# A routed-expert kernel on one core: side copy and gate column move from VectorE to ScalarE, the weight split is reordered, two scatters may be in flight

## The chip, the core and the metric

The kernel runs on one core of a Trainium2 chip. The metric is device time of one execution in microseconds (us). Engines are named as in the profile: PE (TensorE), DVE (VectorE), ACT (ScalarE), POOL (GpSimd), SP (the queue that only issues DMAs here).

## What is computed

Two layers are applied to 2048 tokens of width 256, each a graph step followed by a mixture of experts:

```python
x = x + gnn0(layernorm(x), adj)          # dense 2048 x 2048 adjacency, two matmuls
x = x + moe0(layernorm(x))               # 16 experts, top 2, relu, hidden 1024, layernorm behind
x = x + gnn1(layernorm(x), adj)
x = x + moe1(layernorm(x))               # 8 experts, top 2, gelu, hidden 1024
# an expert e on its tokens:  y = act(x @ W1[e] + b1[e]) @ W2[e] + b2[e], weighted by the gate
```

The reference computes every expert on every token and weights with the sparse gates; the kernel computes an expert only on the tokens that chose it. All matmuls hold fp32 accuracy by a split: an operand is rounded to `hi`, the rest is `lo = x - hi`, and hi*hi, hi*lo and lo*hi are summed.

## The kernel before, in words

After the graph step of layer `l` the normalised token rows are scattered to a DRAM buffer `xs_d[l]`, sorted by expert and padded per expert to tiles of 128 rows. A row holds 256 values, the gates of the token and its number (the last 32 columns, the *side*). A table computed on the chip (`counts`, lines 1139 to 1169) tells for each tile its expert, whether the tile **opens** that expert (is its first), whether it is used, and its place in `xs_d`. Layer 0 has 40 used tiles, layer 1 has 36. The loop over tiles is the part that the diff touches. Every engine runs the same list of tiles with its own instructions; semaphores join them. There is no planner: the order on each engine is the order of its program. Tiles 0 to 3 are written out, then a loop does four tiles a turn, and tiles from 32 on are in a loop that looks whether they are used.

For tile t, in the order in which each engine has its work:

- **PE** (`tile`, `up`, `x_t`, `h_t`, `down`; lines 1721 to 1816): turns the rows of tile t+1 (L1740), multiplies the hidden rows of tile t-1 with W2 (`down`, 24 matmuls, L1759 to L1761), turns the hidden rows of tile t (`h_t`, L1748), multiplies tile t+1 with W1 (`up`, 12 matmuls, L1732 to L1734). `down` waits for `hTlo`, `up` for `xTlo` and the split of W1.
- **DVE** (`tile`, 1381): in layer 0 copies the gate column of tile t (`gate_col`, L1392); adds b1 to the hidden rows in two halves (`hrow`, L1398, reading PSUM); `x_lo` of tile t+1 (L1364) and, right behind it, the **side copy** `side<-xg` (L1366, 128x32 from SBUF to SBUF); if tile t opens an expert, the two halves of `w1lo = raw1 - w1hi` of the next expert (`split1_dyn`, L1358); `add_b2` of tile t-1 (L1376 or L1379); `hTlo` of tile t in two halves (L1412).
- **ACT** (`tile`, 906): the activation of the hidden rows (L915, in layer 0 with the gate as scale); `x_hi` of tile t+1 (L897); if t opens, the two halves of `w1hi` (L887); `hThi` in two halves (L929); the DMA that fetches the rows of tile t+3 (L883; it waits for the side of tile t+1); in layer 1 `weigh` of tile t-1 (L903, waits for DVE's `add_b2`); if t opens, the two halves of `w2hi` (L892).
- **POOL** (`tile`, 575): if tile t-1 opens, the two halves of `w2lo = raw2 - w2hi` (L570, 128x1024 each, all in SBUF); then `scatter` of tile t-1: it waits until the scatter before it has landed, copies the token numbers (L558), waits for the finished rows, and issues an indirect DMA that adds them to the output in DRAM (L562).
- **SP** (`load`, 353): loads W1 and b1 of the expert after next when `w1lo` is done, then W2 and b2 when `w2lo` is done. `raw1` and `raw2` have one buffer each, the split weights two.

The last scatter is waited for, then layer 1's graph step reads the sums (`y_all`).

Of the kernel before, what the change touches and what calls it, by code (L numbers as in the profile page):

```python
# [5 lines left out]
F32 = mybir.dt.float32  # L6
# [9 lines left out]
P = 128  # L16
# [4 lines left out]
def moe_gnn_kernel(nc, x, adj_cols, wgcn1, bgcn1, wgcn12, bgcn12, wg0, bg0, w1_0, b1_0, w2_0, b2_0, gamma, beta,  # L21
# [36 lines left out]
    with ctx:  # L58
# [30 lines left out]
        spare = lasting("spare", [P, 1], F32)  # L89
# [30 lines left out]
        tval = lasting("tval", [P, 3], F32)  # L120
        tcol = lasting("tcol", [P, 5], F32)
        table = lasting("table", [1, 3, TMAX], I32)
# [3 lines left out]
        gate_col = lasting("gate_col", [P, 2], F32)  # L126
# [299 lines left out]
        def _(pool):  # L426
# [121 lines left out]
            def expert_moves(l):  # L548
# [3 lines left out]
                def scatter(pair, odd):  # L552

                    t = 2 * pair + odd
                    if not isinstance(t, int) or t > 0:
                        pool.wait_ge(S(f"y_out{l}"), 16 * t)
                    pool.wait_ge(S(f"side{l}"), t + 1)
                    pool.tensor_copy(idx_use[:, odd:odd + 1], side[:, ds((t % XB) * SIDE + TOKEN - D, 1)]).then_inc(S(f"idx_s{l}"), 1)  # L558
                    pool.wait_ge(S(f"idx_s{l}"), t + 1)
                    pool.wait_ge(S(f"y_ready{l}"), t + 1)  # L560
                    step_apart(pool)
                    pool.indirect_dma_start(sum_d[l], bass.IndirectOffsetOnAxis(idx_use[:, odd:odd + 1], 0), y_sb[odd][:], None,  # L562
                                            bounds_check=N + P - 1, oob_is_err=True, compute_op=ALU.add).then_inc(S(f"y_out{l}"), 16)
# [49 lines left out]
                pool.wait_ge(S(f"y_out{l}"), 16 * (2 * pair + 2))  # L613
# [10 lines left out]
        def _(act):  # L624
# [249 lines left out]
            def experts(l, func):  # L874
# [20 lines left out]
                def x_hi(t, odd):  # L895
                    act.wait_ge(S(f"xt_done{l}"), t + 1)
                    act.activation(xThi[:], PS[:, XG_PS[odd], 0:KD * P].rearrange("p (k t) -> p k t", k=KD),  # L897
                                   ACT.Copy).then_inc(S(f"x_hi{l}"), 1)

# [6 lines left out]
                def tile(pair, odd, first=False, seen=None, ahead=False):  # L906

                    t = 2 * pair + odd
                    if first:
                        e = 0  # L910
                    else:
                        (e, opens), (e_before, _) = seen or (look(act, l, t), look(act, l, t - 1))
                    for b in range(HB):
                        act.wait_ge(S(f"h_biased{l}"), HB * t + b + 1)
                        act.activation(hrow[:, b * BANK:(b + 1) * BANK], hrow[:, b * BANK:(b + 1) * BANK],  # L915
                                       func, scale=gate_col[:, odd:odd + 1] if l == 0 else 1.0).then_inc(S(f"h_act{l}"), 1)
                    x_hi(t + 1, 1 - odd)
                    seen = (look(act, l, t + 1), (e, opens)) if ahead else None

                    if first:  # L920
                        for k in range(KD):
                            split1_dyn(0, k)
                    else:
                        with act.If(opens == 1):
                            for k in range(KD):
                                split1_dyn(e, k)
                    for b in range(HB):
                        act.wait_ge(S(f"ht_done{l}"), HB * t + b + 1)
                        act.activation(hThi[:, b * HCB:(b + 1) * HCB, :],  # L929
                                       PS[:, HT_PS[b], :].rearrange("p (c t) -> p c t", c=HCB),  # L930
                                       ACT.Copy).then_inc(S(f"h_hi{l}"), 1)
                    if first:
                        act.wait_ge(S(f"pad_rest{l}"), 16 * (E - 4))
                    fetch(*tile_at(pair, odd, 3))
                    if first:
                        for q in range(2):
# [60 lines left out]
        def _(dve):  # L997
# [141 lines left out]
            def counts(l):  # L1139
# [29 lines left out]
                dve.tensor_copy(table[:, :, 0:T], PS[0:1, bank, TABLE_AT:TABLE_AT + 3 * T].rearrange("p (a t) -> p a t", a=3)).then_inc(S("routed"), 1)  # L1169
# [183 lines left out]
            def experts(l):  # L1353
# [8 lines left out]
                def x_lo(t, odd):  # L1362
# [3 lines left out]
                    dve.tensor_copy(side[:, ds((t % XB) * SIDE, SIDE)], xg[odd][:, D:RW]).then_inc(S(f"side{l}"), 1)  # L1366

                def add_b2(pair, odd, e):
                    t = 2 * pair + odd
                    dve.wait_ge(S(f"y_done{l}"), t + 1)  # L1370
                    if not isinstance(t, int) or t > 1:
                        dve.wait_ge(S(f"y_out{l}"), 16 * (t - 1))
                    b2 = b2_bc[:, ds(e % 4, 1), :].rearrange("p a d -> p (a d)")
                    if l == 0:
                        dve.wait_ge(S("gate_col"), t + 1)
# [5 lines left out]
                def tile(pair, odd, first=False, second=False, seen=None, ahead=False):  # L1381
# [19 lines left out]
                    seen = (look(dve, l, t + 1), (e, opens)) if ahead else None  # L1401
                    if first:
                        for k in range(KD):
                            split1_dyn(0, k)
                    else:
                        with dve.If(opens == 1):
                            for k in range(KD):
                                split1_dyn(e, k)
                        add_b2(*tile_at(pair, odd, -1), e_before)
                    for b in range(HB):  # L1410
                        dve.wait_ge(S(f"h_hi{l}"), HB * t + b + 1)
                        dve.tensor_tensor(hTlo[:, b * HCB:(b + 1) * HCB, :],  # L1412
                                          PS[:, HT_PS[b], :].rearrange("p (c t) -> p c t", c=HCB),
                                          hThi[:, b * HCB:(b + 1) * HCB, :].bitcast(F32),
                                          ALU.subtract).then_inc(S(f"h_lo{l}"), 1)
# [38 lines left out]
        def _(pe):  # L1454
# [136 lines left out]
            def total(l):  # L1591
# [7 lines left out]
                for f in range(3):  # L1599
# [248 lines left out]
```

## Time and profile before

| | before |
|---|---|
| median of 3 runs | 1084.58 us (1084.34 to 1089.05) |
| the profiled execution, its own time | 1085.54 us |
| its span, first to last instruction | 1082.7 us |
| mean granted TensorE clock | 0.958 of full speed |
| PE busy in the span | 941.7 us (87%) |
| DVE, ACT, POOL busy | 684.8, 503.9, 392.7 us |
| layer 0's expert tiles | about 291 to 607 us |
| layer 1's expert tiles | about 799 to 1072 us |

A row of a timeline gives start in us from the span's start, duration in us, engine, line, operation, what it writes and reads, its shapes and how many instructions the row merges; the bracket is the idle time of the engine before it and what ended that. A row of waits gives total time, number and longest of a wait. PE's busy time overlaps, since matmuls are pipelined: the pace is read from starts.

### The profile page before, as it was taken

The page shows a single profiled execution, that of the slowest core. Times are in us where ns is not written, and L with a number is a line of the kernel's source. Part 1 is how long each engine was busy: PE and PEld are TensorE (multiplying, and loading weights), DVE is VectorE, ACT ScalarE, POOL GpSimd, SP SyncE. Part 2 cuts the span into 40 slices and gives each one's busy share as a digit, 9 for nine tenths or more (in the row PEclk, how much of TensorE's full clock was granted, in tenths as well). Part 3 has the DMA queues.
Part 4 walks back from the last instruction along what each step waited for, and adds up shares of the span by engine and source line. Part 5 has one row for each costly group of instructions (what it writes and reads, how often), then busy time and mean ns, then how long its engine had stood idle before and what let it go on. Part 6 is the DMA issues. An engine that isn't in the chain of part 4 may idle for free. (4 is left out here: it accounts for less than half of the span.)

```text
span 1082.7 us, 23072 instructions
## 1 busy us (share of the span) xinstructions
PE 941.7 (87%) x6112; PEld 829.4 (77%) x6113; DVE 684.8 (63%) x1471; ACT 503.9 (47%) x834; POOL 392.7 (36%) x360
## 2 busy tenths in 40 slices
PE   7899999988599988998998467999669999999994
PEld 6557789988488777887887356899658888888884
DVE  7734556788377765768665466578737656656642
ACT  5233544543065645555554145554425544554531
POOL 3110002266235554546343422246615334424421
PEclk9899999999699999999999798999889999999997
DMA  9800011322856775656465390512456535335221
GB/s 367 356 1 1 20 40 40 109 81 86 278 143 190 213 224 162 194 137 209 128 178 179 88 397 1 214 58 86 133 167 188 144 85 138 94 85 143 36 37 25
DMA packets 82892, 147.66 MB, mean 136 GB/s; under 512 B 7696, under 2 KB 66448, under 8 KB 78736
## 3 DMA queue, kind: packets, MB, share of 16 engines
q1 hardware_dynamic: 57008, 115.42, 30.4%
q0 software_dynamic: 14016, 19.41, 9.6%
q10 hardware_dynamic: 11808, 12.10, 3.9%
q8 instruction: 30, 0.49, 0.2%
q14 instruction: 30, 0.25, 0.1%
HBM read 119.21 MB, written 27.69 MB: 136 GB/s over the span
## 5 line engine op out<-in xcount | busy, mean ns | idle before, releaser
L1759 PE MATMUL PS<-w2hi,hThi 128*128 (+1 forms) x608 | 179.2, 295 | 26.7 <-DVE hTlo L1412 25.3
L1761 PE MATMUL PS<-w2hi,hTlo 128*128 (+1 forms) x608 | 172.6, 284 | 0.0
L1760 PE MATMUL PS<-w2lo,hThi 128*128 (+1 forms) x608 | 172.5, 284 | 0.0
L1759 PEld LDWEIGHTS PS<-w2hi,hThi 128*128 128x128 f32 x608 | 116.8, 192 | 36.6 <-issue 36.3
L1544 PE MATMUL PS<-Xhi,Uhi 128*128 128x256 f32 x512 | 131.4, 294 | 14.5 <-ACT Uhi L673 7.7
L1049 DVE TENSOR_TENSOR Ulo<-AT,Uhi 128x1024 fp32r<-128x1024 f32 x86 | 104.9, 1227 | 55.7 <-ACT Uhi L673 55.0
L1732 PE MATMUL PS<-w1hi,xThi 128*128 (+1 forms) x312 | 131.8, 422 | 4.8 <-DVE xTlo L1364 2.6
L570 POOL TENSOR_TENSOR w2lo<-raw,w2hi 128x1024 f32 (+1 forms) x44 | 113.2, 2794 | 45.9 <-issue 42.0
L1545 PE MATMUL PS<-Xlo,Uhi 128*128 128x256 f32 x512 | 126.5, 285 | 0.0
L1734 PE MATMUL PS<-w1hi,xTlo 128*128 (+1 forms) x312 | 124.6, 399 | 0.0
L1733 PE MATMUL PS<-w1lo,xThi 128*128 (+1 forms) x312 | 124.2, 398 | 0.0
L1398 DVE TENSOR_TENSOR hrow<-PS,b_bc 128x512 f32<-128x512 f32 x152 | 99.8, 683 | 36.8 <-PE PS L1734 26.5
L929 ACT ACTIVATE hThi<-PS 128x512 fp32r<-128x512 f32 x152 | 82.3, 593 | 78.9 <-PE PS L1748 78.9
L1760 PEld LDWEIGHTS PS<-w2lo,hThi 128*128 128x128 f32 x608 | 117.0, 192 | 0.0
L1761 PEld LDWEIGHTS PS<-w2hi,hTlo 128*128 128x128 f32 x608 | 117.0, 192 | 0.0
L1544 PEld LDWEIGHTS PS<-Xhi,Uhi 128*128 128x128 f32 x512 | 98.6, 193 | 17.5 <-issue 9.8
L453 POOL TENSOR_TENSOR powers<-to_pow,half 128x1 f32<-128x1 f32 (+2 forms) x46 | 52.0, 1131 | 144.1 <-DVE to_pow L1082 93.5
L1412 DVE TENSOR_TENSOR hTlo<-PS,hThi 128x512 fp32r<-128x512 f32 x152 | 97.4, 681 | 8.8 <-ACT hThi L929 8.8
L1364 DVE TENSOR_TENSOR xTlo<-PS,xThi 128x256 fp32r<-128x256 f32 x78 | 33.1, 425 | 108.3 <-ACT xThi L897 108.3
L673 ACT ACTIVATE Uhi<-AT 128x1024 fp32r<-128x1024 f32 x86 | 88.9, 1050 | 24.4 <-PE PS L1506 14.1
L1545 PEld LDWEIGHTS PS<-Xlo,Uhi 128*128 128x128 f32 x512 | 98.9, 193 | 0.1
L915 ACT ACTIVATE hrow<-hrow,gate_col 128x512 f32<-128x512 f32 x80 | 54.4, 718 | 94.7 <-DVE hrow L1398 94.5
(201 smaller groups left out, 1877.2 us busy)
## 6 DMA issues: line engine op xcount, KB each, us to landing
raw<-in_L_ffn_W_dram SPq DMA_DIRECT2D x48, 1024.0 KB, 5.9
AT<-in_adj_dram SPq DMA_DIRECT2D x32, 1024.0 KB, 14.6
b_bc<-in_L_ffn_b_dram SPq DMA_DIRECT2D x24, 512.0 KB, 4.6
xg<-xs_d ACTq DMA_DIRECT2D x82, 144.0 KB, 2.1
R<-in_x_dram SPq DMA_DIRECT2D x8, 512.0 KB, 4.6
xs_d<-dummy SPq DMA_DIRECT2D x26, 144.0 KB, 2.8
b_bc<-in_L_ffn_b_dram SPq DMA_DIRECT2D x24, 128.0 KB, 6.0
out_dram<-R SPq DMA_DIRECT2D x16, 128.0 KB, 1.7
```

The source lines that it names most:

```text
L570: pool.tensor_tensor(w2lo[:, slot_w, 4 * q:4 * q + 4, :].rearrange("p a c d -> p (a c) d"), raw2[:, 4 * q:4 * q + 4, :], w2hi[:, slot_w, 4 ...
L1049: dve.tensor_tensor(unit_dst(Ulo[n % 2][:], n), unit_src(n), unit_dst(Uhi[n % 2][:].bitcast(F32), n), ALU.subtract).then_inc(S("alo"), 1)
L1398: dve.tensor_tensor(hrow[:, b * BANK:(b + 1) * BANK], PS[:, H_PS[b], :], bias, ALU.add).then_inc(S(f"h_biased{l}"), 1)
L1412: dve.tensor_tensor(hTlo[:, b * HCB:(b + 1) * HCB, :], PS[:, HT_PS[b], :].rearrange("p (c t) -> p c t", c=HCB), hThi[:, b * HCB:(b + 1) * ...
L1544: pe.matmul(PS[:, o_bank(l, m), 0:D], hi, Xhi[:, j, :], start=(j == 0), stop=False)
L1545: ins = pe.matmul(PS[:, o_bank(l, m), 0:D], hi, Xlo[:, j, :], start=False, stop=False)
L1732: pe.matmul(PS[:, H_PS[b], :], xThi[:, k, :], hi, start=(k == 0), stop=False)
L1733: pe.matmul(PS[:, H_PS[b], :], xThi[:, k, :], lo, start=False, stop=False)
L1734: ins = pe.matmul(PS[:, H_PS[b], :], xTlo[:, k, :], hi, start=False, stop=(k == KD - 1))
L1759: pe.matmul(yp, hThi[:, k, :], hi, start=(k == 0), stop=False)
L1760: pe.matmul(yp, hThi[:, k, :], lo, start=False, stop=False)
L1761: ins = pe.matmul(yp, hTlo[:, k, :], hi, start=False, stop=(k == HC - 1))
```

## The change

- The side copy moves from DVE's `x_lo` to ACT, right behind `x_hi`. The gate column of layer 0 moves from the start of DVE's tile to the start of ACT's tile, with its two waits and a wait of ACT for its own copy.
- On ACT the first half of `w1hi` stays ahead of `hThi`; the second goes behind `hThi`, the fetch and `weigh`, ahead of `w2hi`. On DVE both halves of `w1lo` go from between `x_lo` and `add_b2` to behind `hTlo`, so they stand ahead of the next tile's b1 additions.
- `scatter` counts landings for even and odd tiles apart. It waits for the scatter two tiles back, and for the one just before only if tile t opens an expert (a fourth row of the table, read into a register on POOL).
- The table gets that row: two one-column DVE operations and one small matmul a layer; four small tiles share one allocation.

```diff
@@ scatter (POOL)
-                    if not isinstance(t, int) or t > 0:
-                        pool.wait_ge(S(f"y_out{l}"), 16 * t)
+                    if not isinstance(pair, int) or pair > 0:
+                        pool.wait_ge(S(f"y{odd}_out{l}"), 16 * pair)
                     pool.wait_ge(S(f"side{l}"), t + 1)
                     pool.tensor_copy(idx_use[:, odd:odd + 1], side[:, ds((t % XB) * SIDE + TOKEN - D, 1)]).then_inc(S(f"idx_s{l}"), 1)
                     pool.wait_ge(S(f"idx_s{l}"), t + 1)
+                    if not isinstance(t, int) or t > 2:
+                        other = pool.value_load(table[0:1, 3, ds(t, 1)], min_val=0, max_val=1)
+                        pool.wait_ge(S(f"y{1 - odd}_out{l}"), (pair - 1 + odd + other) * 16)
+                    elif t > 0:
+                        pool.wait_ge(S(f"y{1 - odd}_out{l}"), 16)
                     pool.wait_ge(S(f"y_ready{l}"), t + 1)
...
-                                            bounds_check=N + P - 1, oob_is_err=True, compute_op=ALU.add).then_inc(S(f"y_out{l}"), 16)
+                                            bounds_check=N + P - 1, oob_is_err=True, compute_op=ALU.add).then_inc(S(f"y{odd}_out{l}"), 16)
@@ x_hi and tile (ACT)
                                    ACT.Copy).then_inc(S(f"x_hi{l}"), 1)
+                    act.activation(side[:, ds((t % XB) * SIDE, SIDE)], xg[odd][:, D:RW], ACT.Copy).then_inc(S(f"side{l}"), 1)
...
+                    if l == 0:
+                        if not isinstance(t, int) or t > 1:
+                            act.wait_ge(S(f"y_ready{l}"), t - 1)
+                        act.wait_ge(S(f"side{l}"), t + 1)
+                        act.activation(gate_col[:, odd:odd + 1], side[:, ds((t % XB) * SIDE + GATE - D + e, 1)], ACT.Copy).then_inc(S("gate_col"), 1)
+                        act.wait_ge(S("gate_col"), t + 1)
...
                         with act.If(opens == 1):
-                            for k in range(KD):
-                                split1_dyn(e, k)
+                            split1_dyn(e, 0)
...
                         with act.If(opens == 1):
-
+                            split1_dyn(e, 1)
                             act.wait_ge(S(f"y_done{l}"), t)
                             for q in range(2):
                                 split2_dyn(e, q)
@@ counts (DVE)
+                dve.tensor_tensor(tcol[:, 5:6], tcol[:, 1:2], pid[:, 0:1], ALU.is_equal)
...
+                dve.tensor_tensor(tval[:, 3:4], tval[:, 1:2], tcol[:, 5:6], ALU.is_equal)
@@ x_lo, add_b2 and tile (DVE)
-                    dve.tensor_copy(side[:, ds((t % XB) * SIDE, SIDE)], xg[odd][:, D:RW]).then_inc(S(f"side{l}"), 1)
...
-                    if not isinstance(t, int) or t > 1:
-                        dve.wait_ge(S(f"y_out{l}"), 16 * (t - 1))
+                    if not isinstance(pair, int) or pair > 0:
+                        dve.wait_ge(S(f"y{odd}_out{l}"), 16 * pair)
...
-                    if l == 0:
-                        dve.wait_ge(S(f"side{l}"), t + 1)
-                        if not (first or second):
-                            dve.wait_ge(S(f"y_ready{l}"), t - 1)
-                        dve.tensor_copy(gate_col[:, odd:odd + 1], side[:, ds((t % XB) * SIDE + GATE - D + e, 1)]).then_inc(S("gate_col"), 1)
...
+                    if not first:
+                        add_b2(*tile_at(pair, odd, -1), e_before)
+                    for b in range(HB):
+                        dve.wait_ge(S(f"h_hi{l}"), HB * t + b + 1)
+                        dve.tensor_tensor(hTlo[:, b * HCB:(b + 1) * HCB, :],
...
                         with dve.If(opens == 1):
                             for k in range(KD):
                                 split1_dyn(e, k)
-                        add_b2(*tile_at(pair, odd, -1), e_before)
-                    for b in range(HB):
-                        dve.wait_ge(S(f"h_hi{l}"), HB * t + b + 1)
-                        dve.tensor_tensor(hTlo[:, b * HCB:(b + 1) * HCB, :],
...
@@ total (PE)
-                for f in range(3):
+                for f in range(4):
```

## Rows read from the trace of the kernel before

**Rows 1.** First matmul of `up` (L1732) of single tiles, PE's timeline, both layers.

```profile
299.38 0.49 PE L1732 MATMUL PS<-w1hi,xThi 128*128 x1 [0.36 <-DVE xTlo L1364]
...
380.40 0.48 PE L1732 MATMUL PS<-w1hi,xThi 128*128 x1
...
410.57 0.78 PE L1732 MATMUL PS<-w1hi,xThi 128*128 x1
...
537.28 0.48 PE L1732 MATMUL PS<-w1hi,xThi 128*128 x1
...
807.51 0.49 PE L1732 MATMUL PS<-w1hi,xThi 128*128 x1 [0.41 <-DVE xTlo L1364]
...
844.06 0.48 PE L1732 MATMUL PS<-w1hi,xThi 128*128 x1
...
850.77 0.48 PE L1732 MATMUL PS<-w1hi,xThi 128*128 x1
...
1031.12 0.48 PE L1732 MATMUL PS<-w1hi,xThi 128*128 x1
```

**Rows 2.** Waits of PE, layer 0's tiles, then layer 1's: total us, times, longest.

```profile
PE PS L1759 <- DVE hTlo L1412: 14.3, 21, 1.6
...
PE PS L1759 <- DVE hTlo L1412: 11.1, 10, 1.4
```

**Rows 3.** ACT's and DVE's timelines in a tile that opens no expert (tile 6, layer 1).

```profile
847.93 0.63 ACT L915 ACTIVATE hrow<-hrow 128x512 f32<-128x512 f32 x1 [0.62 <-DVE hrow L1398]
...
850.61 1.09 ACT L929 ACTIVATE hThi<-PS 128x512 fp32r<-128x512 f32 x2 [1.78 <-PE PS L1748]
...
852.48 0.51 ACT L903 ACTIVATE y_sb<-y_sb,side 128x256 f32<-128x256 f32 x1 [0.78 <-issue]
...
848.86 0.42 DVE L1364 TENSOR_TENSOR xTlo<-PS,xThi 128x256 fp32r<-128x256 f32 x1 [0.97 <-ACT xThi L897]
...
851.24 1.29 DVE L1412 TENSOR_TENSOR hTlo<-PS,hThi 128x512 fp32r<-128x512 f32 x2 [0.18 <-ACT hThi L929]
852.66 0.69 DVE L1398 TENSOR_TENSOR hrow<-PS,b_bc 128x512 f32<-128x512 f32 x1
```

**Rows 4.** ACT's, DVE's and POOL's timelines around tile 7 of layer 1, which opens.

```profile
855.44 2.00 ACT L887 ACTIVATE w1hi<-raw 128x1024 f32 x2
...
860.12 1.99 ACT L892 ACTIVATE w2hi<-raw 128x1024 f32 x2
...
856.70 2.36 DVE L1358 TENSOR_TENSOR w1lo<-raw,w1hi 128x1024 f32 x2 [0.61 <-ACT w1hi L887]
...
859.31 1.28 DVE L1412 TENSOR_TENSOR hTlo<-PS,hThi 128x512 fp32r<-128x512 f32 x2
...
863.79 3.68 DVE L1366 COPY side<-xg 128x32 f32 x1
...
862.32 5.10 POOL L570 TENSOR_TENSOR w2lo<-raw,w2hi 128x1024 f32 x2
```

**Rows 5.** The side copy among DVE's groups, 290 to 1075 us: busy us, mean ns.

```profile
L1366 DVE COPY side<-xg 128x32 f32 (+1 forms) x78 | 73.0, 936 | 0.0
```

**Rows 6.** DVE's and POOL's timelines: operations that meet outside the w2lo stretches.

```profile
627.80 0.41 DVE L1238 TENSOR_TENSOR dsr<-powers 128x2 f32<-128x2 f32 x1 [0.78 <-POOL powers L453]
...
627.72 0.46 POOL L533 TENSOR_TENSOR AT<-AT,ident 128x128 f32<-128x128 f32 x1
...
341.88 2.36 DVE L1358 TENSOR_TENSOR w1lo<-raw,w1hi 128x1024 f32 x2 [0.90 <-ACT w1hi L887]
...
343.03 1.25 POOL L558 CAST idx_use<-side 128x1 int32 x1 [2.56 <-DMA acc_d<-y_sb,idx_use]
```

**Rows 7.** A small activation from SBUF to SBUF among ACT's groups by form.

```profile
L706 ACT ACTIVATE ex<-ex 128x32 f32<-128x32 f32 x6 | 1.4, 230 | 5.3 <-DVE ex L1105 5.3
```

**Rows 8.** Loads of a weight matrix, the page's DMA issues: KB, us to landing.

```profile
raw<-in_L_ffn_W_dram SPq DMA_DIRECT2D x48, 1024.0 KB, 5.9
```

**Rows 9.** The last scatter, POOL's timeline.

```profile
1071.19 1.57 POOL L562 DMA_INDIRECT out_dram<-y_sb,idx_use  x1 [0.93 <-POOL idx_use L558]
```

More of the change, by code:

```diff
@@ L88, in moe_gnn_kernel @@
         one = lasting("one", [P, 1], F32)
-        spare = lasting("spare", [P, 1], F32)
         nshift = lasting("nshift", [P, NT], F32)
@@ L119, in moe_gnn_kernel @@
         tcmp = lasting("tcmp", [P, 2, EMAX], F32)
-        tval = lasting("tval", [P, 3], F32)
-        tcol = lasting("tcol", [P, 5], F32)
-        table = lasting("table", [1, 3, TMAX], I32)
+        small = lasting("small", [P, 16], F32)[:]
+        tval, tcol, gate_col, spare = small[:, 0:4], small[:, 4:10], small[:, 10:12], small[:, 12:13]
+        table = lasting("table", [1, 4, TMAX], I32)
         last = lasting("last", [1, 2], I32)
@@ L125, in moe_gnn_kernel @@
         idx_use = lasting("idx_use", [P, 2], I32)
-        gate_col = lasting("gate_col", [P, 2], F32)
         shared = top[0]
@@ L612, in expert_moves @@
                 pool.sem_inc(S("scattered"), 1)
-                pool.wait_ge(S(f"y_out{l}"), 16 * (2 * pair + 2))
+                for odd in range(2):
+                    pool.wait_ge(S(f"y{odd}_out{l}"), 16 * (pair + 1))
                 pool.sem_inc(S("y_all"), 1)
@@ L920, in tile @@
                     if first:
-                        for k in range(KD):
-                            split1_dyn(0, k)
+                        split1_dyn(0, 0)
                     else:
                         with act.If(opens == 1):
-                            for k in range(KD):
-                                split1_dyn(e, k)
+                            split1_dyn(e, 0)
                     for b in range(HB):
@@ L935, in tile @@
                     if first:
+                        split1_dyn(0, 1)
                         for q in range(2):
@@ L1168, in counts @@
                 dve.wait_ge(S("tabled"), l + 1)
-                dve.tensor_copy(table[:, :, 0:T], PS[0:1, bank, TABLE_AT:TABLE_AT + 3 * T].rearrange("p (a t) -> p a t", a=3)).then_inc(S("routed"), 1)
+                dve.tensor_copy(table[:, :, 0:T], PS[0:1, bank, TABLE_AT:TABLE_AT + 4 * T].rearrange("p (a t) -> p a t", a=4)).then_inc(S("routed"), 1)
             def first_w1lo(l, k):
@@ L1370, in add_b2 @@
                     dve.wait_ge(S(f"y_done{l}"), t + 1)
-                    if not isinstance(t, int) or t > 1:
-                        dve.wait_ge(S(f"y_out{l}"), 16 * (t - 1))
+                    if not isinstance(pair, int) or pair > 0:
+                        dve.wait_ge(S(f"y{odd}_out{l}"), 16 * pair)
                     b2 = b2_bc[:, ds(e % 4, 1), :].rearrange("p a d -> p (a d)")
                     if l == 0:
-                        dve.wait_ge(S("gate_col"), t + 1)
                         dve.scalar_tensor_tensor(y_sb[odd][:], b2, gate_col[:, odd:odd + 1], PS[:, Y_PS, 0:D],
@@ L1401, in tile @@
                     seen = (look(dve, l, t + 1), (e, opens)) if ahead else None
+                    if not first:
[3 more added lines that the diff above has]
+                        dve.tensor_tensor(hTlo[:, b * HCB:(b + 1) * HCB, :],
+                                          PS[:, HT_PS[b], :].rearrange("p (c t) -> p c t", c=HCB),
+                                          hThi[:, b * HCB:(b + 1) * HCB, :].bitcast(F32),
+                                          ALU.subtract).then_inc(S(f"h_lo{l}"), 1)
                     if first:
@@ L1408, in tile @@
                                 split1_dyn(e, k)
-                        add_b2(*tile_at(pair, odd, -1), e_before)
-                    for b in range(HB):
-                        dve.wait_ge(S(f"h_hi{l}"), HB * t + b + 1)
-                        dve.tensor_tensor(hTlo[:, b * HCB:(b + 1) * HCB, :],
-                                          PS[:, HT_PS[b], :].rearrange("p (c t) -> p c t", c=HCB),
-                                          hThi[:, b * HCB:(b + 1) * HCB, :].bitcast(F32),
-                                          ALU.subtract).then_inc(S(f"h_lo{l}"), 1)
                     return seen
```

## The prediction

> **What bounds the kernel now.** Read PE's timeline first, at the first matmul of `up` in each tile. In layer 1, tile 6 starts at 844.06 and tile 7 at 850.77, so a tile in which nothing is late takes 6.71 us [rows 1]. From tile 1 (807.51) to tile 32 (1031.12) 31 tiles take 223.6 us where 31 x 6.71 = 208.0 would do: **15.6 us lost**. In layer 0, from 299.38 to 537.28, it is 237.9 us: **29.9 us lost** [rows 1]. PE's work sets the pace of these stretches; only the 45.5 us lost can be won there. In 31 of the tiles PE waits for `hTlo` from DVE ahead of `down`, 25.4 us together [rows 2]; that view puts down what came last, not what began the delay.
>
> What began it is seen on three engines together in an opening tile [rows 4], beside a plain one [rows 3]. Times from here on count from the start of `up` of the tile (844.06 or 850.77). In the plain tile `hTlo` starts at 7.18. In the opening tile it starts at 8.54, since the two halves of `w1lo` (5.93 to 8.29) stand ahead of it. Worse comes one tile later: the side copy starts at 863.79 and takes 3.68 us. It ends at 867.47, just when POOL's two halves of `w2lo` (862.32 to 867.42) are done [rows 4]. DVE does nothing else meanwhile, and the next `add_b2`, `hTlo` and b1 additions stand behind it. The group shows that this is the rule: 78 side copies take 73.0 us [rows 5], where 0.2 us each, what a copy of 32 columns takes on ACT [rows 7], would be 16. There are 22 openings (7 in layer 1, 15 in layer 0, two of those from tile 32 on), so some 57 us of DVE time are lost, 2.6 us an opening. PE sees 15.6 / 7 = 2.2 us of it in layer 1.
>
> **The change, part by part.**
>
> *Side copy to ACT.* DVE loses all of 73.0 us [rows 5]. ACT gains 78 copies of 0.23 us, priced by the nearest row [rows 7]; it stands between `x_hi` and `hThi`, where ACT waits 1.78 us for PE in the plain tile [rows 3], so it costs nothing. In an opening tile it moves `w1hi` from 4.67 to 4.90 [rows 4]; cover again, below. Nothing in [rows 3, 4] shows ACT held by POOL. The fetch waits for the side, now earlier on its own queue: nothing.
>
> *Gate column to ACT.* 40 copies, at most 0.23 us each [rows 7], in layer 0 only, at a moment when ACT is done with tile t-1 and waits for the b1 additions. Its wait for `y_ready` of tile t-2 is over before: DVE does that `add_b2` in tile t-1. Queued behind it is the activation, which cannot start before those additions. Cost 0; after an opening it follows `w2hi`, up to 0.4 with the wait for itself.
>
> *The split, layer 1, walked through [rows 3, 4].* ACT: first `w1hi` 4.90 to 5.94, `hThi` as in a plain tile 6.55 to 7.64, `weigh` 8.42 to 8.93, second `w1hi` to 9.9, the two `w2hi` (1.99 us) to 11.85. DVE: `hTlo` 7.18 to 8.47 as in a plain tile, so PE is not late for `down`. First `w1lo` 8.4 to 9.6, the second (1.2 us) waits for ACT, 9.95 to 11.15. Next late are the b1 additions of the following tile: due at 6.71 + 1.89 = 8.60 (852.66 less 844.06 [rows 3]), they now start at 11.1; the second ends at 12.4. The second activation starts at 12.45, and `x_lo` 0.93 us after it (848.86 less 847.93 [rows 3]), ending at 13.8. `up` of the tile after is due at 2 x 6.71 = 13.42: 0.4 us late, where now an opening costs 2.2. By then DVE has nothing held back, and the delay ends. In layer 0 there is no `weigh`: the second `w1hi` can go at 8.42 at the latest, the second `w1lo` right behind the first at 9.6, and `up` is late by 0.1 at most. I take **0.4 in both layers**, since more instructions also mean more gaps of the kind the brackets call issue (0.78 us in the plain tile [rows 3]). The ends: 0 (all covered) and 1.2 (0.4 and one more such gap).
>
> Sum, layer 1: 15.6 - 7 x 0.4 = **12.8 won**.
>
> Layer 0: 13 openings lie before tile 32. Two follow each other (tiles 12 and 13): from 380.40 to 410.57 three tiles take 30.2 us instead of 20.1, 10.0 lost [rows 1]. There the next expert's `up` waits for `w1lo` itself. Now it ends at 10.8 at best, 4.1 late already; the next loads, which start when `w1lo` and `w2lo` end, then hold the second opening's splits. So between 4.1 and 10.0 stay; I take 6.5, a little under the middle, because POOL gets to `w2lo` earlier. The other 11 leave 11 x 0.4 = 4.4. 29.9 - 6.5 - 4.4 = **19.0 won**. For the two openings from tile 32 on, outside the stretch counted, I take nothing (0 to 4.4, at 2.2 each).
>
> *Loads.* SP's load of W1 starts when `w1lo` ends, now at 11.15 instead of 8.29. With 5.9 us to land [rows 8] it is there at some 17 us plus the bias; the earliest next opening but one tile wants it at 13.42 + 4.9 = 18.3. Cover 1 us, and `hThi` behind it has 0.6 more: nothing, except in the pair counted above.
>
> *Two scatters.* A scatter frees its `y_sb` for the tile two later, and `y_ready` comes once in 6.7 us, so landings rarely hold DVE; the register load stands in POOL's idle time (2.56 us ahead of a token copy [rows 6]). Where it shows is the end: the last scatter waited 0.93 us, ended by the token copy [rows 9], which had waited for the scatter before. The rows' readiness comes shortly before, so I take **0.3 won** (0 to 0.9).
>
> *The table.* Two one-column DVE operations and one matmul a layer, ahead of the first tile: at most 0.41 us each, the longest small operation shown [rows 6], mostly beside the last scatters of the token rows. I take **0.3 lost** for both layers.
>
> Sum: 12.8 + 19.0 + 0.3 - 0.3 = 31.8. The profiled execution took 1085.5 us, so 1053.7; it lies 1.0 us above the median of the runs, so **1053 us** against 1084.58.
>
> **Rivals.**
>
> *A: DVE and ACT stay full.* The walk leaves no play on DVE from 7.18 to 12.4. If code loading or hops add 0.8 us, an ordinary opening costs 1.2 and the 18 of them 14.4 more: 1053 + 14 = **1067**. For it: six halves of over 1 us (`w1hi`, `w2hi`, `w1lo`) go through two engines within some 7 us [rows 4]. Against: each further hop has its row.
>
> *B: the floor.* Openings cost nothing and the pair keeps 4.1: 18 x 0.4 + 2.4 less: **1043**.
>
> *C, slower: `w2lo` gets ahead of `w1lo`.* The side copy is not the only DVE operation that POOL can hold. A DVE operation on two tensors in SBUF, `dsr` at 627.80, ended at 628.21, with a POOL operation that had begun 0.08 earlier and ended at 628.18 [rows 6]. `w1lo` reads two tensors in SBUF; it holds POOL in turn: a token copy, begun at 343.03, ended at 344.28, as `w1lo` did at 344.24 [rows 6]. Now `w1lo` is done long before `w2lo`. After the change they meet: the second `w1lo` starts at 9.95 in layer 1 (9.6 in layer 0), and `w2lo` can start when half of `w2hi` is done, at 10.9 (10.4). Whoever starts first holds the other. The margin is 0.8 to 0.95 us for DVE. Were DVE later by that, `w1lo` would wait for both halves of `w2lo`, 5.1 us [rows 4]: it would start near 15.5, 5.9 late, and `up` with it. In the 11 ordinary openings of layer 0 alone that is 11 x 5.5 = 60 us: 1053 + 60 = **1113**. Against: ACT feeds DVE first, with a half of `w2hi` (1 us) in between, and both slip together. The Trainium skill (SBUF — State Buffer, section SBUF: two separate sides) has this as a rule: VectorE and GpSimd share a port pair, which an exclusive lock gives for a whole instruction to whoever starts first, also when the VectorE operation has two SBUF inputs and the GpSimd one reads SBUF. The two meetings above agree with it. By that rule the sum stands as long as DVE is first, and is C's when it is not.
>
> *D: no gain.* PE's lost time has another cause than DVE's hold, or ACT now holds as long: **1084**. Against: every term of the loss is seen in an opening or the tile after it.
>
> **Chances.** Forecast 0.64, A 0.18, B 0.09, C 0.05, D 0.04. What a measurement of this kernel can tell from no change is about 0.5%, 5.4 us: the forecast, A and B are faster (0.91), D the same (0.04), C slower (0.05). The range reaches past A for a mixture with one or two lost races (5.5 us each), and to near B: **1044 to 1071**.
>
> **What would show it.** No side copy on DVE, 0.2 to 0.3 us on ACT. In the tile after an opening `hTlo` starts about 7.2 after `up`. Tiles 1 to 32 take 210 to 212 us in layer 1, 218 to 220 in layer 0. `w1lo` starts before `w2lo` and stays at 1.2 us a half; a `w1lo` of 3 us or more is C. PE's waits for `hTlo` nearly vanish. The forecast is wrong if an opening still costs PE over 1.2 us.

## The result and the profile after

| | before | after |
|---|---|---|
| median of the runs taken together | 1085.14 us (6 runs) | 1073.7 us (1071.36 to 1077.64, 6 runs) |
| ratio, 95% interval | | 0.989 (0.9864 to 0.9916) |
| span of the profiled execution | 1082.7 us | 1071.8 us |
| mean granted clock | 0.958 | 0.958 |

The change wins 11 us. The forecast was 32, so 1053; the direction was right, the size was not, and 1073.7 lies above the range's end of 1071.

The groups of instructions of the kernel after, by form, 290 to 1075 us (busy us, mean ns; then the idle time before them):

```profile
L903 ACT ACTIVATE side<-xg 128x32 f32 x68 | 14.8, 218 | 0.0
...
L922 ACT ACTIVATE small<-side 128x1 f32 x39 | 7.7, 198 | 44.9 <-issue 37.5 <-DVE y_sb L1386 7.4
...
L1370 DVE TENSOR_TENSOR w1lo<-raw,w1hi 128x1024 f32 x40 | 48.4, 1220 | 3.2 <-ACT w1hi L891 2.0 <-issue 0.6
```

The 73.0 us of DVE's side copies [rows 5] are gone; on ACT the copy takes 218 ns whatever POOL does. `w1lo` takes 1.22 us a half, so it was not held for long anywhere.

PE's waits of the kernel after, layer 0's tiles, then layer 1's (total us, times, longest):

```profile
PE PS L1746 <- issue: 9.7, 8, 2.8
PE PS L1738 <- DVE xTlo L1376: 5.8, 15, 0.9
PE PS L1738 <- DVE w1lo L1370: 4.2, 1, 4.2
...
PE PS L1746 <- issue: 3.2, 3, 1.6
PE PS L1754 <- ACT hrow L926: 2.9, 3, 1.1
PE PS L1738 <- DVE xTlo L1376: 2.6, 7, 0.4
```

The wait for `hTlo` [rows 2] has gone, as forecast, but other waits are there in its place: `up` (L1738) for `xTlo`, 22 times, and the x transpose (L1746) for "issue". `down` is in the middle of PE's tile; `up` is the last thing in it, and in the last tile of a loop body the last thing ahead of the turn (a turn is the jump from the end of the body back to its start). Of layer 0's 9.7 us of "issue", 6.8 lie in the tiles from 32 on; before has 5.5 there, in 4 waits, and none ahead of them.

PE's timeline of the kernel after, first matmul of `up` in single tiles, beside [rows 1]:

```profile
298.72 0.49 PE L1738 MATMUL PS<-w1hi,xThi 128*128 x1 [0.36 <-DVE xTlo L1376]
...
363.91 0.49 PE L1738 MATMUL PS<-w1hi,xThi 128*128 x1 [0.38 <-DVE xTlo L1376]
...
370.65 0.47 PE L1738 MATMUL PS<-w1hi,xThi 128*128 x1
...
377.96 0.49 PE L1738 MATMUL PS<-w1hi,xThi 128*128 x1 [0.33 <-DVE xTlo L1376]
...
406.12 0.49 PE L1738 MATMUL PS<-w1hi,xThi 128*128 x1 [0.34 <-DVE xTlo L1376]
...
526.74 0.49 PE L1738 MATMUL PS<-w1hi,xThi 128*128 x1 [0.34 <-DVE xTlo L1376]
...
799.83 0.49 PE L1738 MATMUL PS<-w1hi,xThi 128*128 x1 [0.38 <-DVE xTlo L1376]
...
1020.34 0.48 PE L1738 MATMUL PS<-w1hi,xThi 128*128 x1
```

Tiles 1 to 32 take 228.0 us in layer 0 (237.9 before, 218 to 220 forecast) and 220.5 in layer 1 (223.6 before, 210 to 212 forecast). So 9.9 and 3.1 us were won where 19.0 and 12.8 stood in the sum. Layer 0's tiles from 32 on, for which the sum had nothing, lost 3.8 (from the starts of `up`, tile by tile). The rest of the span is shorter by 1.7, most of it ahead of the first `up` (0.6) and between the layers (1.0). That makes the 10.9 by which the spans differ. The 1.7 is not shown to be the change's: the first `up` of layer 0 comes at 291.2 us in this profile of the changed kernel and at 294.7 in a second one.

### The profile page after: what moved, and what is told of

Same layout as the page of the kernel before. It is cut to its first block and busy times, and to the rows that moved or that the text cites. A ratio compares the mean times of both kernels' runs of the same rounds, so it can differ in the third digit from the quotient of the medians.

```text
span 1071.8 us, 23396 instructions
## 1 busy us (share of the span) xinstructions
PE 944.4 (88%) x6116; PEld 830.2 (77%) x6117; DVE 623.5 (58%) x1357; ACT 523.5 (49%) x952; POOL 388.8 (36%) x360
## 5 line engine op out<-in xcount | busy, mean ns | idle before, releaser
L1738 PE MATMUL PS<-w1hi,xThi 128*128 (+1 forms) x312 | 132.5, 425 | 13.8 <-DVE xTlo L1376 9.3
L573 POOL TENSOR_TENSOR w2lo<-raw,w2hi 128x1024 f32 (+1 forms) x44 | 108.0, 2517 | 61.8 <-issue 40.2
L565 POOL DMA_INDIRECT acc_d<-y_sb,idx_use x40 | 66.9, 1673 | 133.0 <-DVE y_sb L1386 89.8
L565 POOL DMA_INDIRECT out_dram<-y_sb,idx_use x36 | 56.8, 1578 | 158.6 <-ACT y_sb L908 139.0
## 6 DMA issues: line engine op xcount, KB each, us to landing
AT<-in_adj_dram SPq DMA_DIRECT2D x32, 1024.0 KB, 14.8
```

What stands on the lines that cost most here:

```text
L573: pool.tensor_tensor(w2lo[:, slot_w, 4 * q:4 * q + 4, :].rearrange("p a c d -> p (a c) d"), raw2[:, 4 * q:4 * q + 4, :], w2hi[:, slot_w, 4 ...
L1738: pe.matmul(PS[:, H_PS[b], :], xThi[:, k, :], hi, start=(k == 0), stop=False)
```

## Experiments: is the side copy the gain, and the order the loss?

Theory 1: the copy's move is all the gain, and the new order of the weight halves gives much of it back, because it turns a wait in the middle of the tile into one at its end. Theory 2: ACT, which got more work, is the new limit. Theory 3: POOL and the scatters set the pace. Before was measured beside each run; its medians were 1085.9 to 1086.9 us.

**The copy's form.** The kernel before, with a copy of 17 columns (all that is used of the side):

```diff
-  dve.tensor_copy(side[:, ds((t % XB) * SIDE, SIDE)], xg[odd][:, D:RW])
+  dve.tensor_copy(side[:, ds((t % XB) * SIDE, 17)], xg[odd][:, D:D + 17])
```

> The kernel before, with VectorE's side copy cut from 32 to 17 columns (an odd count; the 16 gates and the token index are in these 17, nothing else is used). If the copy was held by GpSimd's w2lo because of its form (an even count, SBUF to SBUF, one input), the long copies go: the copy takes under 0.3 us everywhere, and the time falls to 1055 to 1066. If the hold is not one of form, the copy still takes up to 3.7 us and the time stays at 1084 (1081 to 1087).

1085.7 us, ratio 0.9999 (0.9977 to 1.0021): a miss. Timelines of DVE and POOL of this kernel:

```profile
1020.18 3.68 DVE L1366 COPY side<-xg 128x17 f32 x1
...
1018.50 5.31 POOL L570 TENSOR_TENSOR w2lo<-raw,w2hi 128x1024 f32 x2
```

The copy ends at 1023.86, as POOL's second half does at 1023.81: held just as in [rows 4], at half the columns. The hold is one of operands and partner, not of length. The Trainium skill (VectorE: DVE Perf Modes, section Mode 2×_2P) lets a copy from SBUF to SBUF take both read ports with an odd outer count too, if source and destination have the same one. That agrees with the row; my expectation had overlooked it.

**The copy alone.** The kernel before with only the side copy on ACT:

```diff
 # DVE, x_lo
-  dve.tensor_copy(side[...], xg[odd][:, D:RW]).then_inc(S(f"side{l}"), 1)
 # ACT, x_hi, behind xThi
+  act.activation(side[...], xg[odd][:, D:RW], ACT.Copy).then_inc(S(f"side{l}"), 1)
```

> The kernel before, with the side copy alone moved to ScalarE; gate column, split order and scatters as before. Theory 1 (the side copy is all the gain, and the new order of the halves gives most of it back): 1055 to 1065, so 8 to 18 us below the changed kernel. Theory 2 (ScalarE is the new bound, whatever is added to it costs): 1070 to 1080. Theory 3 (scatters and GpSimd set the tile): 1070 to 1080.

**The order undone.** The changed kernel with `w1hi` and `w1lo` where they were; copy, gate column, scatters and table as changed:

```diff
 # ACT: ahead of hThi again
-  split1_dyn(e, 0)
+  for k in range(KD): split1_dyn(e, k)
 # ACT: no half behind weigh
-  split1_dyn(e, 1)
 # DVE: the two w1lo from behind hTlo to ahead of add_b2
```

> The changed kernel with both w1hi halves again ahead of hThi on ScalarE and both w1lo halves again ahead of add_b2 and hTlo on VectorE; side copy and gate column on ScalarE and the scatters as changed. Theory 1: within 4 us of the run with the side copy alone, 1055 to 1065. Theory 2: 1068 to 1076, since ScalarE has as much work as in the changed kernel.

**The order alone.** The kernel before with the new order of the halves and nothing else.

> The kernel before with only the split order changed: second w1hi half behind hThi on ScalarE, both w1lo halves behind hTlo on VectorE; side copy and gate column stay on VectorE. Theory 1: no gain, 1078 to 1092, the side copy still held by w2lo, now ahead of xTlo of the tile after. If the order is what brings the gain of the changed kernel: 1076 or less.

Measured on one chip: copy alone 1069.9 us (ratio 0.986, 0.9827 to 0.9893), order undone 1068.9 (0.9854, 0.982 to 0.9888), order alone 1086.8 (1.0012, 0.9995 to 1.0029). So the copy alone wins 16.6 us, more than the whole change. Theory 1 had its direction right and its size wrong: both runs lie above its 1055 to 1065, they are 4 to 5 us below the changed kernel where it had 8 to 18, and the order undone falls into theory 2's 1068 to 1076. So these runs don't yet rule out ACT as the limit of the new order. Gate column, scatters and table together are worth 1.0 us, which these runs can't tell from nothing. The order alone wins nothing, as theory 1 had it: the copy is still held, only later in the tile, as DVE's and POOL's timelines of that kernel show:

```profile
446.23 4.62 DVE L1365 COPY side<-xg 128x32 f32 x1
...
445.54 5.26 POOL L570 TENSOR_TENSOR w2lo<-raw,w2hi 128x1024 f32 x2
```

The two that matter were run again side by side on one chip:

> The changed kernel again, on the chip of the runs beside it: 1071 to 1077.

> The changed kernel with the order of the halves undone, on the same chip as the changed kernel. If the order costs what the single runs say: 3 to 6 us below it, 1066 to 1071; if that was a difference of chips or runs: the same as the changed kernel.

The changed kernel took 1074.75 us (1073.45 to 1078.55), the one with the order undone 1070.07 (1067.6 to 1070.93). The order costs 4.7 us. By the starts of `up` (31 tiles, the two profiles of each kernel) it costs them in layer 1, 220.5 and 220.5 us against 215.7 and 215.7, and in layer 0's tiles from 32 on, 65.2 and 66.4 against 62.6 and 61.4. In layer 0's tiles 1 to 32 the changed kernel is the faster one: 228.0 and 228.3 against 229.9 and 231.4. PE's waits with the order undone, layer 0:

```profile
PE PS L1765 <- DVE hTlo L1418: 8.2, 12, 1.1
PE PS L1746 <- issue: 5.6, 4, 2.0
...
PE PS L1738 <- DVE xTlo L1377: 1.3, 2, 0.9
```

With the old order it is `down` that waits, 12 times, and the waits for "issue" fall from 9.7 us in 8 to 5.6 in 4, all from tile 32 on. That the wait moves with the order, from `down` to `up`, is theory 1's part, shown. Nothing speaks for theory 3: the scatters' change is within the 1.0 us above. What holds `up` in the new order, DVE or ACT, was the next question.

## Experiments: what holds `up` after an opening

ACT and DVE of the changed kernel around tile 10 of layer 0, which opens (tile 11's `up` starts at 370.65, tile 12's at 377.96, so tile 11 took 7.31 us, 0.60 over; ACTq is ACT's queue issuing a DMA):

```profile
370.49 1.09 ACT L938 ACTIVATE hThi<-PS 128x512 fp32r<-128x512 f32 x2 [0.36 <-PE PS L1754]
371.71 0.35 ACTq L887 DMA_DIRECT2D xg<-xs_d  x1
372.40 1.07 ACT L891 ACTIVATE w1hi<-raw 128x1024 f32 x1 [0.82 <-issue]
373.37 1.99 ACT L896 ACTIVATE w2hi<-raw 128x1024 f32 x2
375.26 0.18 ACT L922 ACTIVATE small<-side 128x1 f32 x1
375.56 1.34 ACT L926 ACTIVATE hrow<-hrow,small 128x512 f32<-128x512 f32 x2
376.81 0.36 ACT L901 ACTIVATE xThi<-PS 128x256 fp32r<-128x256 f32 x1
...
371.12 1.29 DVE L1411 TENSOR_TENSOR hTlo<-PS,hThi 128x512 fp32r<-128x512 f32 x2 [0.48 <-ACT hThi L938]
372.33 2.53 DVE L1370 TENSOR_TENSOR w1lo<-raw,w1hi 128x1024 f32 x2
374.77 1.28 DVE L1403 TENSOR_TENSOR hrow<-PS,b_bc 128x512 f32<-128x512 f32 x2
377.20 0.42 DVE L1376 TENSOR_TENSOR xTlo<-PS,xThi 128x256 fp32r<-128x256 f32 x1 [1.14 <-ACT xThi L901]
```

From `hThi` on ACT has no gap over 0.15 us but the 0.82 us ahead of its second `w1hi` half, in which the fetch is issued. DVE has none either up to the end of its b1 additions at 376.05. Which of the two is the limit can't be read from this; it takes runs that free one at a time.

**DVE freed.** The first `w1lo` half goes ahead of `add_b2`:

```diff
 # DVE
+  with dve.If(opens == 1): split1_dyn(e, 0)
   add_b2(*tile_at(pair, odd, -1), e_before)
   ...
   with dve.If(opens == 1):
-      for k in range(KD): split1_dyn(e, k)
+      split1_dyn(e, 1)
```

> The changed kernel with the first w1lo half moved on VectorE ahead of add_b2 and hTlo, the second left behind hTlo; ScalarE as changed. Walk of an opening tile from the start of its up: xTlo ends 5.2, first half 5.95 to 7.2, add_b2 to 7.8, hTlo 7.8 to 9.0 (down due 9.7), second half to 10.25, hrow of the next tile to 11.5, its xTlo to 12.9, up of the tile after due 13.42. Theory 1 (the gain is given back because both halves stand behind hTlo): an ordinary opening costs nothing, 1056 to 1064. Rival (VectorE has no room for the two halves in any order): 1068 to 1076.

1075.9 us (1072.59 to 1079.93): no gain, a miss. Tile 11 of layer 0 (its `up` at 373.53) still takes 7.31. The second `w1lo` half now waits for ACT's second `w1hi`, and ends 4.3 us after that `up`, where it ended 4.2 after it:

```profile
376.57 1.23 DVE L1370 TENSOR_TENSOR w1lo<-raw,w1hi 128x1024 f32 x1 [0.54 <-ACT w1hi L891]
```

The time lies in the rival's 1068 to 1076, but this row puts the limit on ACT, not on DVE's room.

**ACT freed too.** On top of that the fetch goes ahead of `hThi`:

```diff
 # ACT
+  if not first: fetch(*tile_at(pair, odd, 3))
   for b in range(HB): act.wait_ge(S(f"ht_done{l}"), ...)    # hThi
-  fetch(*tile_at(pair, odd, 3))
```

> The changed kernel with the first w1lo half ahead of add_b2 on VectorE (as in the earlier run of that) and with ScalarE's fetch (row load and DMA issue) moved ahead of hThi, so that the second w1hi half follows hThi directly. It should start at about 8.0 us after the up of the opening tile instead of 8.5. If ScalarE's chain is the limit: up is held by 0.1 to 0.2 instead of 0.34, and the time is 1068 to 1073, below the 1075.9 of the run without it. If not: 1074 to 1078.

1069.7 us (1068.0 to 1072.08), where the expectation had it for ACT's chain as the limit. Tiles 7, 9, 22 and 31 of layer 0, each behind an opening, now take 6.76 or less. Others got worse, by a new wait, ACT's for the load of W2; ACT's, POOL's and SP's timelines of this kernel (SPq is SP's queue):

```profile
372.44 2.01 ACT L896 ACTIVATE w2hi<-raw 128x1024 f32 x2 [1.60 <-DMA b_bc<-in_L_ffn_b_dram]
...
358.68 5.12 POOL L573 TENSOR_TENSOR w2lo<-raw,w2hi 128x1024 f32 x2
...
363.83 0.38 SPq L357 DMA_DIRECT2D raw<-in_L_ffn_W_dram  x1
```

`raw2` has one buffer, so its load starts when `w2lo` ends at 363.80, and the next expert's `w2hi` gets it at 372.44. From `w2lo`'s start that is a ring of 13.8 us; with the first half of `w2hi` ahead of it (1 us) it is 14.8, against 13.4 for the two tiles of an expert. ACT waits for W2's load 7.7 us in layer 0, in 5 tiles. Why this load took 8.6 us, where those of [rows 8] take 5.9, these runs don't show.

**ACT freed further.** On top of that the second `w2hi` half leaves its place behind the first and goes into the next tile (the "next run" of the expectation is the run just shown):

```diff
 # ACT, behind x_hi of tile t+1
+  if not (first or second):
+      with act.If(opened == 1): split2_dyn(e_before, 1)
```

> The next run's kernel, and on ScalarE the second w2hi half of an opening tile is also moved into the tile after it, behind that tile's x_hi and side copy. If in the changed kernel ScalarE's chain (hThi, fetch, second w1hi half, two w2hi halves, gate column, two act) holds xTlo of the tile after an opening, it is now 1 us shorter, the acts follow hrow at once, and up is no longer held: an ordinary opening costs 0 to 0.2 us instead of 0.6, loop turns are covered again: 1056 to 1065. If VectorE alone is full: 1070 or more.

1076.0 us: a miss, and dearer than without it. It lies where the expectation has DVE alone full, but the traces show another cause. A later `w2hi` half makes `w2lo` later (in tile 22 it ends 9.8 us after `up`, where it ended at 8.5), and so the same load. Tiles 12 to 14 of layer 0, the pair of openings, take 32.6 us where the run before takes 28.3.

**ACT alone freed.** The changed kernel with only the fetch moved; both `w1lo` halves behind `hTlo` as changed:

> The changed kernel with only the fetch moved ahead of hThi on ScalarE; both w1lo halves stay behind hTlo on VectorE. If both engines hold the tile after an opening within 0.1 us of each other (VectorE: hTlo, two halves, hrow; ScalarE: hThi, fetch, second half, two w2hi halves), freeing ScalarE alone gives no more than freeing VectorE alone gave: 1072 to 1076. If ScalarE alone was the limit: 1068 to 1071.

1066.8 us (1064.51 to 1068.82), ratio 0.983 (0.9788 to 0.9872): 7 to 8 us below the changed kernel's 1073.7 and 1074.75, which were measured on other chips, and below both ranges. Freeing ACT alone wins what freeing DVE alone did not, so the limit was ACT, not both; my expectation was wrong. Tiles 1 to 32 take 226.2 us in layer 0 (228.0 in the changed kernel) and 215.9 in layer 1 (220.5). ACT's and DVE's timelines, the same tile as above (tile 11's `up` at 372.62, tile 12's at 379.68: 7.06):

```profile
371.82 0.35 ACTq L887 DMA_DIRECT2D xg<-xs_d  x1
372.46 1.09 ACT L940 ACTIVATE hThi<-PS 128x512 fp32r<-128x512 f32 x2 [0.36 <-PE PS L1755]
373.43 1.06 ACT L891 ACTIVATE w1hi<-raw 128x1024 f32 x1
374.49 2.01 ACT L896 ACTIVATE w2hi<-raw 128x1024 f32 x2
376.41 0.18 ACT L922 ACTIVATE small<-side 128x1 f32 x1
377.28 1.34 ACT L926 ACTIVATE hrow<-hrow,small 128x512 f32<-128x512 f32 x2 [0.69 <-DVE hrow L1404]
...
376.56 1.28 DVE L1404 TENSOR_TENSOR hrow<-PS,b_bc 128x512 f32<-128x512 f32 x2
```

The fetch now lies in ACT's wait for PE, the second half follows `hThi` at once, and it is ACT that waits for DVE (0.69). What is left of the opening is 0.35 us instead of 0.60.

**Layer 1's `weigh`.** It stands at the same place as the fetch. First on top of the run with a half ahead on DVE and the fetch ahead, then without the half ahead:

```diff
 # ACT, layer 1
+  with act.If(opens == 1): split1_dyn(e, 1)
   weigh(*tile_at(pair, odd, -1), e_before)
   with act.If(opens == 1):
-      split1_dyn(e, 1)
       act.wait_ge(S(f"y_done{l}"), t)
```

> The kernel with the first w1lo half ahead and the fetch ahead (1069.7), and in layer 1 ScalarE's weigh of the tile before moved from between hThi and the second w1hi half to behind that half. If in layer 1 weigh does what the fetch did in layer 0, the second half starts 0.8 us earlier, and the openings of layer 1 (0.9 to 1.4 us each in seven tiles) fall to 0.2 to 0.6: 1064 to 1068. If VectorE's turn of the loop and not ScalarE is what is late there: 1068 to 1071.

> The changed kernel with two moves on ScalarE alone: the fetch ahead of hThi, and in layer 1 weigh behind the second w1hi half; VectorE's order as changed. If what ScalarE does between hThi and the second half is the step that the forecast left out, both gains add: 1060 to 1065, below the 1066.8 with the fetch alone. If weigh was worth something only with a first half ahead on VectorE: 1066 to 1069.

1063.5 us (ratio 0.9799, 0.9758 to 0.9839) and 1066.0 (0.9811, 0.9786 to 0.9837). The first agrees, a little below its range: tiles 4, 8 and 24 of layer 1, each behind an opening, fall to 7.0 to 7.2 us, from 7.8 to 8.0 without it. In the second the gains don't add: 0.8 us below the run with the fetch alone is not to be told from nothing, and it is what the other reading had. What layer 1's tiles 1 to 32 lose (over 208.0) shows more: 10.9 us in the changed kernel (12.5 less 1.6 of the clock, below), 10.7 with the half ahead on DVE, 7.9 with the fetch alone ahead, 6.8 with `weigh` behind too, 9.1 with the fetch and a half ahead on DVE, 3.9 with all three. So `weigh` is worth 1.1 us there with DVE's order as changed and 5.2 with a half ahead: once the fetch is out of ACT's way, what one engine is spared shows only if the other is spared too. The kernel at 1063.5 is the fastest of the study and beats both before and after; from the two beside it (1066.8 and 1066.0) the intervals don't set it apart.

## Experiments: the turns of the loop

The tiles 4 to 31, sure to be used, run in a loop of 4 tiles a body. In the changed kernel tiles 8, 20 and 28 of layer 0, each the first of a body behind a tile whose `up` was held, take 7.9 to 8.0 us; tiles 16 and 24, first of a body with no hold ahead, take 6.82 and 6.85. PE's timeline of the changed kernel, x transposes in tiles 16 and 20:

```profile
415.71 0.38 PE L1746 MATMUL PS<-ident,xg 128*128 128x128 f32 x2
...
444.80 0.43 PE L1746 MATMUL PS<-ident,xg 128*128 128x128 f32 x2 [0.69 <-issue]
```

So a turn costs 0.1 us behind a plain tile and 1.2 behind a held one. With the order undone the same three tiles take 7.0 to 7.1. Fewer turns should cost less, so three kernels were given bodies of 14 tiles: the changed one, the one with the order undone (the expectation's "third run"), and the one with a half ahead on DVE (the last expectation's "run before this"):

```diff
 # all four engines
-  with pe.Fori(1 + PEEL[l], SURE[l] // 2, 2) as first_pair:
-      for n in range(4):
+  with pe.Fori(1 + PEEL[l], SURE[l] // 2, 7) as first_pair:
+      for n in range(14):
```

> The changed kernel with the loop over the sure tiles turned after 14 tiles instead of after 4, on all four engines (2 turns per layer instead of 7); the work and its order are the same. If part of what the new order gives back is paid at loop turns (TensorE held at the last instruction of the body by xTlo, VectorE by the second w1hi half, so that neither reaches the turn ahead of time): 1064 to 1069, the times for which TensorE's x transpose waits for issue in layer 0 fall from 9.7 us by 4 or more. If turns cost nothing of their own: 1072 to 1076.

> The same long turns with the order of the halves undone (the third run of this study). If a turn costs only where a wait stands at the end of the body, the long turns win less here than in the changed kernel: 0 to 3 us against 1068.9, so 1066 to 1069. If a turn costs the same wherever it comes, they win as much here as there.

> The run before this with turns after 14 tiles as well. Theory 1: no wait is left at the body's end, so the turns win 0 to 4 us more: 1054 to 1062. If the turns cost by themselves: 5 or more below the run before.

1080.6, 1075.6 and 1079.3 us: 3 to 7 more than the same kernels with short bodies (1073.7, 1068.9, 1075.9), all misses. PE's timeline of the first of these, ahead of tile 18's x transpose in layer 0 and in layer 1, and in tile 19:

```profile
436.30 0.69 PE L1746 MATMUL PS<-ident,xg 128*128 128x128 f32 x2 [5.28 <-issue]
...
933.28 0.68 PE L1746 MATMUL PS<-ident,xg 128*128 128x128 f32 x2 [3.32 <-issue]
...
445.09 0.38 PE L1746 MATMUL PS<-ident,xg 128*128 128x128 f32 x2
```

The turns at tiles 8, 20 and 28 did go (6.76 or less each), so the 1.2 us was the turn's. But the one turn left, at tile 18, costs 7.5, 6.8 and 7.8 us in layer 0, where tile 17 was held, and 6.2, 4.9 and 4.6 in layer 1, where it was not. Two things are seen there: the gap ahead of the transpose, 2.7 to 5.4 us, in which PE does nothing; and the granted clock, which falls to 0.50 (1.2 of 2.4 GHz) in that gap or right behind it in all six. In layer 0 of the first kernel PE is idle from 431.0 to 436.3, and the clock is at 0.50 from 433.9 to 440.7.

Why the gap is long, the pages' DMA queues say in part: the changed kernel, then the same with bodies of 14 tiles (packets, MB, share of the 16 DMA engines):

```profile
q8 instruction: 31, 0.51, 0.2%
q14 instruction: 33, 0.26, 0.1%
...
q8 instruction: 58, 0.95, 0.4%
q14 instruction: 78, 0.64, 0.2%
```

From tile 9 to tile 31 of layer 0 the traces have 1 packet of the kind "instruction" in the changed kernel and 34 with the long body, 6 of them in PE's gap. So code is loaded all along with 14 tiles a body, and hardly with 4. That PE's gap is a wait for code fits this, but is not shown: no view names what ended the gap.

> The run beside it with the loop over the sure tiles turned after 2 tiles instead of 4, on all four engines (14 turns per layer instead of 7). A turn after 14 tiles cost 5 to 7 us, one after 4 tiles 1.2 us where up was held before it and 0.1 where not. If the cost of a turn grows with the body, these turns are nearly free: 1056 to 1062. If each turn costs about the same once up is held, twice as many cost up to 8 us more: 1066 to 1072.

With bodies of 2 tiles ("the run beside it" is the kernel with the two moves on ACT) 1075.1 us beside 1066.0 on the same chip: the second reading, a little more than its 8. In layer 0 tiles 8, 10, 18, 20, 26 and 28 pay 1.2 us, the same as with 4 tiles, and tiles 16, 24 and 30, behind tiles with no hold, 0.1. A body of 2 or 4 tiles makes no difference to a turn; one of 14 made its turn dear in all six cases.

## Why the prediction was wrong in size

The copy's side of it held. DVE lost its 73.0 us, ACT pays 17 us for them (78 x 0.218) and nobody waits there; C did not come, and its margin was about as worked out (tile 7, below). The 0.3 for the end measured 0.4. One sign held only in part: in the tile after an opening, where `hTlo` was to start about 7.2 us after `up`, it starts at 7.3 in five of ten tiles of layer 0 (4 to 31, without the pair), at 7.9 to 9.0 in the other five, and at 7.4 to 9.6 in layer 1. Copy alone wins 16.6 us, though, not 32: with the old order an opening still holds `down` (PE waits 10.4 us for `hTlo` in layer 0 and 4.4 in layer 1 in that run). The rest was to come from the order, and that is where it failed.

**The term of 0.4 us an opening.** Layer 0: I walked DVE alone to the end there ("the second `w1lo` right behind the first at 9.6, and `up` is late by 0.1 at most"), and DVE did that to the tenth: in tile 10 (its `up` at 363.91) the halves start at 8.42, b1 additions at 10.86. ACT was walked only to its second half (8.42 at the latest, measured 8.49): that half, `w2hi` and the gate column, costed at 0, keep it busy until the first activation at 11.65, and 0.34 us pass between `xTlo`'s end and `up`. Measured 0.6 in this opening, 0.35 once the fetch is out of the way. Layer 1: the walk gave b1 additions at 11.1. DVE's and POOL's timelines of the changed kernel in tile 7 (its `up` starts at 842.42), which is the last of a body:

```profile
852.61 1.23 DVE L1370 TENSOR_TENSOR w1lo<-raw,w1hi 128x1024 f32 x1 [0.57 <-ACT w1hi L891]
854.94 1.29 DVE L1403 TENSOR_TENSOR hrow<-PS,b_bc 128x512 f32<-128x512 f32 x2 [1.11 <-issue]
...
853.75 4.91 POOL L573 TENSOR_TENSOR w2lo<-raw,w2hi 128x1024 f32 x2
```

The second half starts 1.1 us ahead of `w2lo`, so DVE wins the race of C. It ends 11.4 after `up`, 0.3 later than walked; then DVE, which had waited for ACT at the end of the body, pays for its turn, and the additions come at 12.52. Of layer 1's seven openings the three at turns (tiles 4, 8, 24) cost 1.7 to 2.1, the others 0.6 to 1.1: 9.3 us in place of 2.8. In layer 0 the eleven cost 7.8 in place of 4.4.

**The turns had no term.** They cost PE 3.6 us in layer 0 (tiles 8, 20, 28) and 1.2 in layer 1 (tile 20); with the order undone the same tiles cost 1.1 and 0.9. "More instructions also mean more gaps" and the upper end of 1.2 an opening saw the size of such gaps but not their place: the new order puts a wait at the end of the body on PE and on DVE, where the old one has PE's in the middle of the tile.

**The pair** (6.5 in the sum) cost 8.0: three tiles from 377.96 to 406.12 take 28.16 us for 20.13. PE's wait for `w1lo` there, 4.2, is about the lower end I gave. Another 1.6 is no wait at all: in tile 13 (390.27 to 398.60) PE is busy throughout, at a granted clock of 0.80. The kernel before has the same 8.33 us there, also at 0.80, so 1.6 of the 10.0 that I read as lost to waits was the clock. **The tiles from 32 on** (nothing, 0 to 4.4 won) lost 3.8 in layer 0: their loop turns after every pair, and with the order undone that loss is 0 to 1.3 (in tile 36, which lost 1.5 of the 3.8, the granted clock was 0.84). In layer 1 another 1.6 us went in tile 25 (970.64 to 978.96), where PE is busy throughout at a granted clock of 0.79. In the second profile of the changed kernel tile 25 takes 6.76, but tile 9 takes 8.31, again at 0.79. Each of the two comes right behind a tile (24 and 8) that was held behind an opening, lies at a turn and cost 2.1 us. The profiles of before and of the order undone have no such stretch in layer 1's tiles 1 to 31; whether the new order brings it is not shown.

Together: openings 3.4 + 6.5, turns 3.6 + 1.2, pair 1.5, run tiles 3.8, clock 1.6 and 1.0 that I can't place make 22.6 us that the sum had and the run did not; the 1.7 won elsewhere brings that to 20.9, which is 31.8 less 10.9. Of the rivals A named the mechanism, ACT and DVE full, and priced it at 1067. The forecast's own condition for being wrong, over 1.2 us an opening, was met in layer 1 (1.3), not in layer 0 (0.7).

Not tried: what the 0.35 us left in layer 0 would need, a second `raw2` buffer, and scatters, gate column and table one by one.

## What to carry to other kernels

When a piece of work goes behind another, list what each engine's own stream has between the release and the piece, DMA issues, register loads and branches too, and walk every engine that feeds it: moving one fetch of 0.35 us was worth more than half of what the whole change had won. A wait moved to the end of a loop body cost twice here, once as a wait and once as a turn of 1.2 us in place of 0.1; that the engine can no longer reach the turn ahead of time is my reading of it. An engine relieved of a hold exposes the next ring, here the single buffer of raw W2, so it is worth writing down that ring's period before moving anything in it.

## What the chip showed that I had not expected

A turn of the loop cost PE 0.1 us behind a plain tile and 1.2 us behind one whose last instructions were held, with bodies of 2 and of 4 tiles alike, and 4.6 to 7.8 us with a body of 14 tiles, held or not, most of it 2.7 to 5.4 us of "issue" ahead of the first transpose; the clock fell to its lower level there too. The Trainium skill (Advanced Engine Details and Errata, section Control Flow Timing) gives 51 ns for a branch and 108 ns for one with a compare; only the covered turn is near that, and the measurement decides. The long body comes with loads of code, 34 instruction packets in 22 tiles of layer 0 where the short one has 1; that they make the turn dear is likely, but no run sets it apart.
